# 32-row score and output matmuls per two groups, a ScalarE square root in the last value norms, and new instruction lists

**Trace summary.** The page is one execution under the profiler, slowest core; times in us unless marked ns, Lnnn a source line. Parts: engine busy times, 40 slices in busy tenths (PEclk is TensorE's granted clock), DMA queues, the critical chain, the costliest instruction groups (busy, mean ns, idle before and its releaser), DMA issues.

```text
span 212.6 us, 3366 instructions
## 1 busy us (share of the span) xinstructions
PE 174.5 (82%) x1036; PEld 117.6 (55%) x1036; DVE 121.8 (57%) x336; ACT 89.7 (42%) x233; POOL 94.3 (44%) x179
## 2 busy tenths in 40 slices
PE   0799998999999999999983069999943799967670
PEld 0364854455664565488972047877723565746560
DVE  0125699678779946364632152118178487989631
ACT  1025882463545536235444045646430476350332
POOL 9524329970426952020546772011019643472262
PEclk9999999999999999999999758999995799999999
DMA  6999203000000100261123494001021200001102
GB/s 211 302 322 368 74 0 150 0 3 2 5 0 0 52 25 34 94 222 51 49 92 108 124 365 154 28 25 49 0 74 35 66 3 0 0 17 34 52 0 99
DMA packets 16402, 17.47 MB, mean 82 GB/s; under 512 B 3040, under 2 KB 13824, under 8 KB 16384
## 3 DMA queue, kind: packets, MB, share of 16 engines
q1 hardware_dynamic: 11504, 12.75, 18.0%
q10 hardware_dynamic: 4112, 2.41, 3.8%
q0 software_dynamic: 768, 2.10, 3.0%
HBM read 7.82 MB, written 5.77 MB: 64 GB/s over the span
## 4 chain that ended last, share of the span: by engine, by line
PE 68%; DVE 10%; POOL 9%; issue 5%; DMA 3%; ACT 3%; POOLq 0%; SPq 0%; DVEq 0%; ACTq 0%
PE bank L1437 25%; PE bank L1522 8%; PE bank L1661 6%; PE bank L1432 6%; PE bank L1676 5%; PE bank L1543 5%; POOL yg L459 3%; PE bank L1767 3%; PE bank L1539 2%; DMA x_sb<-in_x 2%; PE bank L1644 2%; PE bank L1563 2%; POOL rstd L406 1%; PE bank L1768 1%; POOL xs_d L448 1%
## 5 line engine op out<-in xcount | busy, mean ns | idle before, releaser
L1437 PE MATMUL bank<-f_w,oT 128*128 128x512 f32 (+4 forms) x80 | 27.8, 494 | 0.2 <-ACT oT L763 0.2
L1045 DVE TENSOR_TENSOR probs<-bank,con 128x512 f32<-128x512 f32 x32 | 20.6, 684 | 9.5 <-PE bank L1522 9.5
L1522 PE MATMUL bank<-qx,kT 64*128 64x512 f32 x64 | 19.8, 640 | 1.4 <-DVE probs L1045 1.3
L1437 PEld LDWEIGHTS bank<-f_w,oT 128*128 128x128 f32 x80 | 14.4, 191 | 10.2 <-issue 5.7
L389 POOL TENSOR_TENSOR rsin<-qk,rope_tab 128x256 f32<-128x256 f32 x16 | 11.2, 723 | 17.7 <-ACT qk L629 17.4
L1751 PE MATMUL bank<-probs,con 128*128 128x256 f32 x40 | 11.8, 450 | 7.7 <-POOL probs L503 6.3
L1437 PE MATMUL bank<-w_qk,xT 128*128 128x512 f32 x32 | 17.2, 665 | 0.6 <-DVE xT L967 0.6
L1661 PE MATMUL bank<-xsT,slot_w 128*128 128x128 f32 x112 | 15.3, 293 | 0.0
L1751 PEld LDWEIGHTS bank<-probs,con 128*128 128x128 f32 x40 | 9.0, 231 | 10.8 <-DVE probs L1230 7.0
L1661 PEld LDWEIGHTS bank<-xsT,slot_w 128*128 128x128 f32 x112 | 14.7, 210 | 0.3 <-issue 0.2
L646 ACT ACTIVATE qx<-bank,con 128x256 f32<-128x256 f32 x32 | 12.5, 479 | 3.4 <-PE bank L1432 2.0
(11 more groups left out here) (153 smaller groups left out, 388.0 us busy)
## 6 DMA issues: line engine op xcount, KB each, us to landing
slot_w<-ctxT SPq DMA_DIRECT2D x14, 256.0 KB, 3.8
xs_d<-xs SPq DMA_DIRECT2D x2, 896.0 KB, 8.5
xs<-xs_d SPq DMA_DIRECT2D x6, 256.0 KB, 3.1
ys_d<-qkr ACTq DMA_DIRECT2D x6, 256.0 KB, 2.1
x_sb<-in_x SPq DMA_DIRECT2D x4, 256.0 KB, 6.7
ctx_sb<-in_ctx SPq DMA_DIRECT2D x1, 1024.0 KB, 10.3
out<-x_sb SPq DMA_DIRECT2D x8, 128.0 KB, 1.8
con<-shape_constants SPq DMA_DIRECT2D x1, 410.5 KB, 3.3
```

The costliest lines, as they stand in the source:

```text
L1045: eng.tensor_tensor(probs[:, i % 2, 4 * g:4 * g + 4, :], bank[3 + g % 2][:, :].rearrange("p (h n) -> p h n", h=4), causal.unsqueeze(1).to_ ...
L1437: last = eng.matmul(dst, lhsT[:, k, :], w[:, k, :], start=(k == 0), stop=(k == KT - 1))
L1522: eng.matmul(bank[3 + half][:, :], kT[rows_, i % 2, f, :], qx[rows_, i % 2, f, :, :].rearrange("p h n -> p (h n)"), start=True, stop=True) ...
```

**Old kernel.**

- median of 3 runs (lowest to highest): 215.92 us (214.7 to 216.08)
- the profiled execution: time, span: 214.37 us, 212.6 us
- busy PE, DVE, ACT, POOL: 174.5, 121.8, 89.7, 94.3 us
- mean granted clock of TensorE: 0.958
- the expert products, all 14 slots: up (L1661), down (L1676): 15.3, 13.4 us
- outputs of attention: probs x v (L1543), q x state (L1539): 12.0 us x256, 6.9 us x32
- ScalarE's expansion of q (L646): 12.5 us x32, 479 ns each

**Reference program.**

```python
# 1 attention: 16 heads of 16, chunks of 128 tokens, decay folded into q and k
q, k = rotate(silu(x @ Wq)), rotate(silu(x @ Wk));  v = x @ Wv
o = tril(q k^T) v  (within a chunk)  +  (decayed q) S  (second chunk, S from the first)
x = layernorm(x + (rmsnorm_per_head(o * sigmoid(x @ Wg1 @ Wg2)) * w) @ Wo)
# 2 experts: each token goes to one of 4 experts (by token id)
x = layernorm(x + where(expert == e, (silu(x @ ctx[e]^T) * (x @ ctx[e]^T)) @ ctx[e]^T, ...))
# 3 along the batch axis of length 4: x = silu(x_prev * c0 + x * c1); q, k, v, g;
#   causal product of pairs with a two-way choice per head, then
o = (o - mean(o)) / sqrt(var(o) + 1e-5)      # per head of 16
x = layernorm(x + (silu(g) * o) @ Wout)
```

**Patch.** Scores: a call covers 32 rows (two heads) of either half of 64, for both feature tiles, with 256 columns each, where it was 64 rows (four heads) and 512 columns. The mask of q is made for two heads instead of four. Scores of two groups are waited for together, the masks write two strided pairs of heads, and `attend` goes through two groups at a time, with the product with the state cut into four 32-column parts. The inverse root of chunk 1's last value norms starts from ScalarE's square root and a reciprocal with one Newton step, instead of an integer guess with three steps; the integer version stays for chunk 0. A first square root on one column is issued early on ScalarE. The lists of all engines have a new order; of these, TensorE's from the eighth attention tile on is shown.

```diff
@@ -37,12 +37,13 @@
 C_ROPE = C_CAUSAL + P
 C_DECAY = C_ROPE + 2 * 2 * HD
 C_HEAD = C_DECAY + 2 * H
-C_CHUNK = C_HEAD + 4
+C_CHUNK = C_HEAD + 2
 C_ROPE2 = C_CHUNK + H
 C_TRIL = C_ROPE2 + L * 2 * HK
 C_POW = C_TRIL + L * L * H
 C_SLOT = C_POW + 1
-C_END = C_SLOT + P
+C_EPS = C_SLOT + P
+C_END = C_EPS + 1
 
 
 SLOTS = 7
@@ -74,11 +75,12 @@
         c[:, C_ROPE + half * 2 * HD:C_ROPE + (half + 1) * 2 * HD] = rope(p + P * half, HD).reshape(P, -1)
     c[:, C_DECAY:C_DECAY + H] = np.exp(-slope[None, :] * (p[:, None] - 64.0))
     c[:, C_DECAY + H:C_DECAY + 2 * H] = np.exp(-slope[None, :] * (64.0 - p[:, None]))
-    for n in range(4):
-        c[:, C_HEAD + n] = p // HD % 4 == n
+    for n in range(2):
+        c[:, C_HEAD + n] = p // HD % 2 == n
     c[:, C_ROPE2:C_ROPE2 + L * 2 * HK] = rope(-np.arange(L), HK).reshape(1, -1)
     c[:, C_TRIL:C_TRIL + L * L * H] = 2.0 * np.repeat(np.tril(np.ones((L, L))).reshape(-1), H)[None]
     c[:, C_POW] = -0.5
+    c[:, C_EPS] = LN_EPS
     c[:, C_SLOT:C_SLOT + P] = p[None, :]
     return c
 
@@ -206,6 +208,8 @@
         amat = sb("amat", [P, 10 * H])
         fvar = sb("fvar", [P, L * H])
         frs = sb("frs", [P, L * H])
+        froot = sb("froot", [P, L * H])
+        warm = sb("warm", [P, 1])
         after4 = oT[:, :, :].rearrange("p b (c k n) -> p b c k n", c=2, k=KT)
         conv, uT = after4[:, 0, :, :, :], after4[:, 1, :, :, :]
         fT = onT
...
@@ -633,7 +637,7 @@
                 if i == 0:
                     eng.wait_ge(S_("zeros"), 1)
                 if i >= 3:
-                    eng.wait_ge(S_("o_made"), 4 * (i - 2))
+                    eng.wait_ge(S_("o_made"), 2 * (i - 2))
                     eng.wait_ge(S_("state_made"), min(i - 2, L))
                 eng.activation(v_sb[:, i % 3, :, 0:HD], heads(bank[1][:, 0:D]), ACT.Copy).then_inc(S_("v_copied"), 1)
 
@@ -641,8 +645,8 @@
                 eng.wait_ge(S_("qkT_made"), i + 1)
                 if i >= 2:
                     eng.wait_ge(S_("scores_made"), 4 * (i - 1))
-                    eng.wait_ge(S_("o_made"), 4 * (i - 1))
-                for n in range(4):
+                    eng.wait_ge(S_("o_made"), 2 * (i - 1))
+                for n in range(2):
                     eng.activation(qx[:, i % 2, :, n, :], two(bank[2][:, 0:2 * P]), ACT.Copy,
                                    scale=con[:, C_HEAD + n:C_HEAD + n + 1]).then_inc(S_("q_expanded"), 1)
                 if i >= L:
@@ -676,7 +680,7 @@
                    .then_inc(S_("ctxT_copied"), 1)
 
             def copy_oT(i):
-                eng.wait_ge(S_("o_made"), 4 * (i + 1))
+                eng.wait_ge(S_("o_made"), 2 * (i + 1))
                 if i >= 2:
                     eng.wait_ge(S_("o_back"), i - 1)
                 eng.activation(oT[:, i % 2, :], bank[5][:, :], ACT.Copy).then_inc(S_("oT_copied"), 1)
@@ -800,6 +804,15 @@
                 eng.activation(y[:, j, :], bank[out_bank(g)][:, l * D:(l + 1) * D], ACT.Identity, bias=shift[:, 2, j:j + 1],
                                scale=rstd[:, 2, j:j + 1]).then_inc(S_("out_done"), 1)
 
+            def ready_roots():
+                eng.activation(warm[:, :], con[:, C_EPS:C_EPS + 1], ACT.Sqrt).then_inc(S_("warm"), 1)
+
+            def root_values(g0, g1):
+                s = slice(GROUPS[g0][1] * H, GROUPS[g1][2] * H)
+                eng.wait_ge(S_("f_var"), g1 + 1)
+                eng.activation(froot[:, s], fvar[:, s], ACT.Sqrt, scale=1.0 / HD, bias=con[:, C_EPS:C_EPS + 1])\
+                   .then_inc(S_("f_root"), 1)
+
             def copy_fT(g):
                 c, l0, l1 = GROUPS[g]
                 eng.wait_ge(S_("fT_made"), L * c + l1)
...
             keep_prev(6)
-            copy_step(6)
             silu_conv(7)
+            copy_fT(1)
+            square_values(2)
             copy_step(7)
-            square_values(2)
-            copy_fT(1)
             finish(0)
             finish(1)
+            root_values(2, 2)
             square_values(3)
-            square_values(4)
             copy_fT(2)
             finish(2)
             finish(3)
+            square_values(4)
+            root_values(3, 4)
             copy_fT(3)
             copy_fT(4)
             finish(4)
@@ -1041,10 +1057,11 @@
             def mask_scores(i, g):
                 eng.wait_ge(S_("scores_made"), 4 * i + g + 1)
                 if i >= 2:
-                    eng.wait_ge(S_("o_made"), 4 * (i - 1))
-                eng.tensor_tensor(probs[:, i % 2, 4 * g:4 * g + 4, :],
-                                  bank[3 + g % 2][:, :].rearrange("p (h n) -> p h n", h=4),
-                                  causal.unsqueeze(1).to_broadcast([P, 4, P]), ALU.mult).then_inc(S_("probs"), 1)
+                    eng.wait_ge(S_("o_made"), 2 * (i - 1))
+                eng.tensor_tensor(probs[:, i % 2, :, :].rearrange("p (f r h) n -> p f r h n", f=KT, h=2)[:, :, g, :, :],
+                                  bank[3 + g % 2][:, :].rearrange("p (f h n) -> p f h n", f=KT, h=2),
+                                  causal.unsqueeze(1).unsqueeze(1).to_broadcast([P, KT, 2, P]), ALU.mult)\
+                   .then_inc(S_("probs"), 1)
 
             def decay_state(b):
                 eng.wait_ge(S_("state_made"), b + 1)
@@ -1255,7 +1272,18 @@
                 eng.wait_ge(S_("f_var"), g1 + 1)
                 if c:
                     eng.wait_ge(S_("f_gated"), L)
-                inverse_root(frs[:, s], fvar[:, s], (l1 - l0) * H, 1.0 / HD, LN_EPS, "f_rstd")
+                if not c:
+                    inverse_root(frs[:, s], fvar[:, s], (l1 - l0) * H, 1.0 / HD, LN_EPS, "f_rstd")
+                    return
+                n = (l1 - l0) * H
+                v, a = newton[:, 0, 0:n], newton[:, 1, 0:n]
+                link(eng.tensor_scalar(v, fvar[:, s], 1.0 / HD, LN_EPS, ALU.mult, ALU.add))
+                eng.wait_ge(S_("f_root"), ROOTS[g0] - 1)
+                link(eng.reciprocal(frs[:, s], froot[:, s]))
+                link(eng.scalar_tensor_tensor(out=a, in0=v, scalar=-0.5, in1=frs[:, s], op0=ALU.mult, op1=ALU.mult))
+                link(eng.tensor_tensor(a, a, frs[:, s], ALU.mult))
+                eng.scalar_tensor_tensor(out=frs[:, s], in0=a, scalar=1.5, in1=frs[:, s], op0=ALU.add, op1=ALU.mult)\
+                   .then_inc(S_("f_rstd"), 1)
 
             def stats3(g):
                 c, l0, l1 = GROUPS[g]
...
@@ -1508,24 +1536,28 @@
                     eng.wait_ge(S_("xT_copied"), TILES)
                 transpose2(bank[7], qkr[:, i % 2, D:2 * D]).then_inc(S_("kT_made"), 1)
 
-            def scores(i, f):
-                eng.wait_ge(S_("q_expanded"), 4 * i + 4)
+            def scores(i, r):
+
+                eng.wait_ge(S_("q_expanded"), 2 * i + 2)
                 eng.wait_ge(S_("kT_copied"), i + 1)
-                for half in range(2):
-                    done = 4 * i + 2 * f + half
-                    if done >= 2:
-                        eng.wait_ge(S_("probs"), done - 1)
-                    else:
-                        eng.wait_ge(S_("ctxT_copied"), 4)
-                        eng.wait_ge(S_("gate_sig"), 4)
-                    rows_ = slice(64 * half, 64 * half + 64)
-                    eng.matmul(bank[3 + half][:, :], kT[rows_, i % 2, f, :],
-                               qx[rows_, i % 2, f, :, :].rearrange("p h n -> p (h n)"),
-                               start=True, stop=True).then_inc(S_("scores_made"), 1)
-
-            def attend(i, g):
-
-                if g == 0:
+                done = 4 * i + 2 * r
+                if done:
+                    eng.wait_ge(S_("probs"), done)
+                else:
+                    eng.wait_ge(S_("ctxT_copied"), 4)
+                    eng.wait_ge(S_("gate_sig"), 4)
+                for f in range(KT):
+                    for half in range(2):
+                        rows_ = slice(64 * r + 32 * half, 64 * r + 32 * half + 32)
+                        last = eng.matmul(bank[3 + half][:, f * D:(f + 1) * D], kT[rows_, i % 2, f, :],
+                                          qx[rows_, i % 2, f, 0:2, :].rearrange("p h n -> p (h n)"),
+                                          start=True, stop=True)
+                        if f:
+                            last.then_inc(S_("scores_made"), 1)
+
+            def attend(i, r):
+
+                if r == 0:
                     if i:
                         eng.wait_ge(S_("oT_copied"), i)
                     else:
@@ -1534,14 +1566,19 @@
                     if i >= L:
                         eng.wait_ge(S_("state"), i - L + 1)
                         eng.wait_ge(S_("q_plain"), i - L + 1)
-                eng.wait_ge(S_("probs"), 4 * i + g + 1)
-                if i >= L:
-                    eng.matmul(bank[5][:, g * P:(g + 1) * P], state[:, i - L, g // 2, P * (g % 2):P * (g % 2) + P],
-                               qp[:, i % 2, g // 2, :], start=True, stop=False)
-                for n in range(4):
-                    h = 4 * g + n
```

(236 more changed lines are left out.)

290 lines of the change are left out of this document (137 added, 153 removed).

**Effect.** Faster: a run takes 2.9% less time than it did.

| | before | after |
|---|---|---|
| median of 4 runs (lowest to highest) | 215.35 us (214.7 to 216.08) | 210.22 us (207.37 to 211.62) |
| ratio to before | | 0.971 (95% interval 0.966 to 0.977) |
| profiled execution: time, span | 214.37 us, 212.6 us | 210.53 us, 208.7 us |

The kernel became 2.9% faster by the ratio; the medians lie 5.1 us apart, where 13 us had been forecast. The ratio compares fast executions alone, and of the four after, those of 210.53 us (the profiled one) and 211.62 us count as slow. The four lie further apart than those before.

What follows compares the result with a forecast made beforehand. TensorE was taken as the limit through attention, VectorE later, once chunk 1's rows come earlier. Gains of 8 + 5 + 1 + 1 less 2 for new waits, 13 us under 215.9, gave about 203 us, 8 in 10 between 192 and 213.

Steps and rivals of the forecast that it cites:

- the narrow scores cost the same: Attention on TensorE: 32-row score pairs of 256 columns stream as many columns as before, 19 to 20 us expected against 19.8.
- the split state product saves at most 1 us: Attention on TensorE: cutting the products with the state into parts was to save 1 us at most.
- coarser waits and the early root cost 1 to 3 us before 45 us: Before 45 us: waits for two masks at once and the early square root with its table load may cost 1 to 3 us.
- the shorter root gives about 1 us in the tail: In the tail: six links of about 0.2 us saved, 1.2 us less the time of ScalarE's root.
- the first hole closes and gives 8 us: TensorE, 112 to 135 us: moved chunk 0 expert products cover the 8.5 us wait for chunk 1's rows; about 8 us less idle.
- chunk 1's rows come 15 to 25 us earlier: Chunk 1's products precede the steps, so its gathered rows should be there some 15 to 25 us before 169.02.
- VectorE then gives half back: Behind 126 us: VectorE, with nearly 50 us of work left, becomes the limit and gives perhaps half back; another 5 us gained.

**Why the prediction was right in its direction and more than twice too large.**

**The main cause.** The kernel took 210.2 us instead of 215.4 (ratio 0.971, interval 0.966 to 0.977) because four parts of the change gain and one gives back. The forecast was too large because its main term, 8 us from closing TensorE's wait for chunk 1's rows, was counted without its price: the expert products that were moved to close it are what the first four steps wait for, and the whole new order gave 3.7 us. Built up one part at a time, each against the kernel before on the same chip:

| | median | ratio (95% interval) |
|---|---|---|
| new order alone | 211.4 us | 0.984 (0.979 to 0.989) |
| and the state product in four strips | 208.46 us | 0.972 (0.967 to 0.977) |
| and the 32-row scores, calls by two groups, short expansion of q | 206.82 us | 0.957 (0.946 to 0.967) |
| and ScalarE's late square roots | 204.97 us | 0.954 (0.949 to 0.960) |
| and the early square root: the whole change | 210.22 us | 0.971 (0.966 to 0.977) |

So the order gives 1.6 points and the strips of the state product 1.2, and the early root on one column takes 1.7 back; at these steps the intervals do not overlap. The steps of the third and fourth rows are no larger than their intervals, and the traces show them as 206.6 to 205.1 to 203.3 us of span.

The 1.5 us by which the third row's trace is shorter are not the narrow scores'. About 0.7 us are there at the first scores (32.97 against 32.28 us), behind a stretch with a granted clock of 0.79 from 22 to 30 us that only the trace of the second row has. The other 0.8 us are three waits of TensorE for ScalarE's copies of q and k (0.33, 0.21 and 0.27 us), which are gone in the trace of the third. The shorter expansion of q is the likely reason, but no run made it alone, and that the clock goes with the kernel was not shown.

**That the narrow scores cost the same, and the split state product saves at most 1 us.** The first half was right: 18.8 us after and 19.8 us before, and in the new order without an early root 18.1 us narrow and 18.4 us wide. The second half was a term sized too small. With the strips alone, in the new order, the kernel took 208.5 us instead of 211.4, and two groups of outputs 1.01 us instead of 1.45. By the state product's own busy time, 6.9 us before and 6.7 us after, there was little to save. But the cost was not in that row alone: the strip products with v that stood between two full-width products also took 0.35 us from start to next start, and 0.22 us between strips of their own kind. Nor are full-width products slow among themselves, as these two lines of the trace after show:

```profile
122.71 1.95 PE L1698 MATMUL bank<-xsT,slot_w 128*128 128x128 f32 x16
124.50 0.60 PE L1681 MATMUL bank<-con,xs 128*128 128x128 f32 x4
```

Sixteen instructions are eight products, and they took 1.79 us, 0.22 us each. So a full-width product and a set of strips would take 0.44 us without a price for the change of shape, and alternating they took 0.77 us. It is the change from one shape to the other that TensorE was spared. The Trainium skill, page TensorEngine Tiling (Array Packing), section Key Properties, says that "Changing tiling mode (not just tile) drains the TensorE"; the trace agrees, with 0.33 us for two changes, or 0.1 to 0.2 us at each. In the old order the same edit gave 0.7% instead of 1.2%. More of the groups stood alone there between products of another shape (one such went from 0.67 to 0.58 us); that this is the whole reason was not shown.

**That coarser waits and the early root cost 1 to 3 us before 45 us.** The waits for two masks cost almost nothing: after the change TensorE waits for masks 0.2 us ahead of its scores and 0.2 us ahead of its outputs, and before it waited 1.3 us. The cost is the early root's. Without it the kernel took 204.97 us instead of 210.22 (ratios 0.954 and 0.971). In the two traces the last scores end at 86.24 and 91.69 us, 5.45 us apart, and this can be followed: 2.8 us are there at the first scores (32.35 against 35.11), of which 1.4 is a longer wait for the last expert copy behind the table load of 1.28 us; the projection and the scores behind it run 1.7 us longer at half the granted clock; and the next silu, behind a second load, makes TensorE wait 0.8 us. ScalarE is busy only 7.0 us of the 18 from 27 to 45 us. What counts is that the load stands on the path to the first scores. The Trainium skill, page ScalarE: Activation LUTs, section What ACT_TABLE_LOAD costs, gives about 1283 ns for a load, of whatever size; the three loads of 1.28 us agree. The other 1.4 us at the first scores are a stretch at a granted clock of 0.70 and 0.50 between 26 and 30 us, ahead of the load. The load can't be the cause of that: the traces of the new order alone and of the new order with strips, which have no square root on ScalarE, show such a stretch too (0.79 from 22 to 30 us), and the trace without the early root happens to have none. The second stretch, 36 to 42 us, comes behind the longer wait. The three traces of kernels with the early root all have one there, and the seven others, the kernel before among them, have none; whether every execution with the early root has it is open. Between the executions at nearly the same mean clock, 207.37 us at 0.990 and 204.84 us at 0.986, the early root costs 2.5 us. So the term was between 2.5 us, within the forecast, and the 5.2 us by which the medians differ, and part of that spread is the clock's.

**That the shorter root gives about 1 us in the tail.** Right, and nearly twice as much. From the end of the last step to TensorE's last product it is 17.1 us with ScalarE's roots and 19.0 without. Two roots stand on this path, and each is ready about 1 us sooner: TensorE's waits for the values that they scale fell from 2.2 and 1.0 us to 1.1 us and nothing. The last root took 1.5 us from its variances on (196.84 to 198.33 us), and in the kernel before 2.46.

**That the first hole closes and gives 8 us.** The hole did close: the wait of 8.5 us for chunk 1's rows is gone. It did not give 8 us. With the new order alone the last projection ended 6.9 us earlier (106.21 instead of 113.15), and chunk 0's first gather 6.1 us later (124.69 instead of 118.58). This is the step that failed: the prediction left out that chunk 0's own expert products are what its gathers, its norms and all eight steps wait for. To move them behind the last projection is to delay the first four steps: step 0 began 6.3 us later (136.28 instead of 129.94 us), and step 3 3.1 us later. Two kernels show that much of this is a trade: with the new order only up to these products it took 222.7 us, as TensorE waited 10.5 us for chunk 0's rows; with the new order only behind them 216.4 us. Both halves together, with nothing else changed, took 211.4 us.

The hole had a second price, which the forecast left out on the other side. The granted clock was 0.50 from 120 to 128 us before, from within the wait on to its end and behind it, and the same sixteen instructions of the expert products took 3.31 us there and 1.95 us after. Before:

```profile
122.49 1.11 PE L1644 MATMUL bank<-con,xs 128*128 128x128 f32 x4 [8.48 <-DMA xs<-xs_d]
...
126.79 3.31 PE L1661 MATMUL bank<-xsT,slot_w 128*128 128x128 f32 x16
```

After, the clock stayed at 1.00 from 112 to 135 us, but it fell to 0.50 at 150 us, and step 2 took 5.02 us instead of 3.23.

**That chunk 1's rows come 15 to 25 us earlier, and VectorE then gives half back.** The rows came as forecast for three of chunk 1's four tiles: their gathers began at 144.23 us instead of 159.36 and the two behind it, and the rows of the first two were in at 148 and 150 us, about 20 us ahead of the 169.02 from which the forecast counted. The fourth gather came only 6.6 us earlier. Little of this reached the steps. Step 4 began 9 us earlier (160.99 instead of 169.98), though its normed rows were there at 154.8, as step 3 stood ahead of it until 158.7; step 5 began only 3.8 us earlier, step 7 only 0.5. VectorE alone is not the limit in this stretch: it is busy 11.1 us of 15 from 150 to 165, and of the 12 us of the chain below it has about 4.5. The chain of waits after, behind step 3 (start, duration, what ran):

```profile
157.41 0.35 POOL side L485
...
157.83 0.45 POOL same L491
...
160.49 1.08 DVE probs L1197 x2
...
161.59 1.10 DVE dots L1203
...
162.78 0.35 DVE amat L1233 x2
163.14 2.59 POOL probs L507 x2
...
165.83 3.27 PE bank L1788 x14
169.12 0.60 ACT ctx_sb L796
```

Chunk 0's second group of pairs needs step 3, which now ends 3.2 us later than before, at 158.7; its sums stand ahead of step 5 in TensorE's list. And with all expert products done by 141 us, TensorE has nothing to run while a step's transpose, convolution and silu pass through VectorE and ScalarE. The waits view shows it, each step's wait about 1.2 us, where before there was one of 0.2 us for this releaser:

```profile
PE bank L1465 <- ACT oT L767: 3.6, 3, 1.3
...
PE bank L1465 <- ACT gate L778: 2.1, 2, 1.4
```

From 135 to 165 us TensorE idles 5.5 us in many pieces, and before it idled 6.3 us in one, for pair products of GpSimd that stood in its list behind a gather, which had itself waited 3.6 us for chunk 1's results.

**The tail read from two traces alone misled as well.** From the last step's start to the end the span is 28.1 us before and 24.7 after, so that nearly all the gain seemed to arise there. With the old order put back in that part alone, the last step came 3.6 us earlier, the tail took 4.1 us longer, and the time was 210.7 us, that of the changed kernel. A later last step with a shorter tail is one and the same work placed differently.

**What to carry to other kernels.**

When work is moved into an engine's idle stretch, ask what waits for the moved work itself; the hole closes, and another may open where its consumers stand. On TensorE, look at the start-to-start times of neighbours rather than at one group's busy time, as products of unlike shape beside each other cost both. Take no function from another ScalarE table ahead of time inside a stretch that others wait for: place it where no other table is wanted any more, and look in the trace whether the table is still loaded when it is used. And before a small difference between two kernels is put down to the edit, compare the granted clock of the two traces stretch by stretch.

**What the runs showed of the hardware.**

- A full-width float32 product of 128x128 by 128 columns followed by four strips of 32 took 0.77 us in steady alternation (67.42 to 68.19 in the new order alone), and two sets of four strips, which compute the same, 0.44 us (71.39 to 71.83 with the strips). Full-width products among themselves took 0.22 us each (eight from 122.71 to 124.50 after).
- A call of scores took 1.07 us from start to next start as four 32-row products of 256 columns (87.52 to 88.59 after), and 1.06 us as two 64-row ones of 512 (86.61 to 87.67 before).
- A table load of ScalarE took 1.28 us at all places, and a table that was loaded once had to be loaded again after another function's table.
- The granted clock fell to 0.50, that is from 2.4 to 1.2 GHz, at two places early in the profiled execution after: 0.70 and 0.50 in the windows from 26 to 30 us, out of a stretch in which TensorE had been busy without a break, and 0.76, 0.50 and 0.89 in those from 36 to 42 us, shortly after it had idled 2.3 us. The kernel without the early root kept 1.00 through both. The first place is also in traces without any square root on ScalarE, the second in none of them.
- Around a wait of TensorE of 8.5 us (114 to 122.5 us in the kernel before) the granted clock was 0.50 from 120 to 128 us, and sixteen instructions that took 1.95 us at 1.00 took 3.31 us.
